# Image 0 in pairs of chunks, a PSUM place and a stage place for its silu, a third stage buffer, and all instruction orders written anew

## The chip, the cores and the metric

The kernel runs on the eight cores of one Trainium2 chip. The batch of 16 images is cut by image: each core has two, image 0 and image 1, and never talks to another core. The metric is the device time in microseconds of the slowest core for one execution. A profile shows one execution on the slowest core; its engines are PE (TensorE), DVE (VectorE), ACT (ScalarE), POOL (GpSimd) and the queue of SP (SyncE), which issues loads and stores.

## The reference, cut to what matters

Two layers, each with a residual. `gn` is a group normalisation over 32 groups of 8 channels and all pixels, without gain.

```python
y  = gn(x)                                   # 16 x 256 x 128 x 128, float32
a  = y[:, :64]                               # four kinds of 16 channels
p  = haar_inverse(dwconv3x3(haar(a)))        # one of the four bands for each kind
y  = concat([p, y[:, 64:]])
x1 = x + silu(y * scale + shift)             # batch norm with given mean and variance
W  = softplus(P) * mask + 1e-3 * eye         # 256 x 256, banded
x2 = x1 + einsum('oi,bihw->bohw', W, gn(x1))
```

The first layer needs the mean and variance of every group of x before any silu; the second needs those of x1 before any product. The residual of the second layer and the normalisation are folded into the weights, so that x2 = lhs * x1 + bias.

## The kernel before, in words

**Data.** The channels of an image are three parts. A is the 64 channels that go through the Haar transform, D the last 64, C the 128 between. A and D put two halves of the picture on the 128 partitions, so each has 8 chunks of 128 x 1024 float32 (512 KB), and C has 16. All 32 chunks of image 0 lie in SBUF at once (45 slots in `xs_all` and `last_c`); image 1 is loaded into spare slots and then into the slots that image 0's products have freed.

**Steps of one image.** `bn` takes batch-norm sums of a chunk in two halves (line 779); in image 0 D's sums are instead taken by ScalarE, `measure_d`, one square and one identity for a chunk (line 606). `stats` and `scales` turn the sums into a scale and a shift for a part: VectorE, a small matmul across the group (line 442), VectorE (a chain of some 14 dependent small steps). `haar` writes the transformed A into a padded tile: a vertical step (line 840, or two instructions on POOL, lines 685 and 687) and one across (line 845). `conv` is 9 tap matmuls on a pair of A chunks (line 436), `edges` corrects its border, `keep` copies image 1's convolutions from PSUM to the tile `u`. `silu_a`, `silu_d`, `silu_c` (lines 581, 590) put silu into a place, `add_*` (lines 885, 891) or an accumulating DMA from POOL, `copy_*` (line 697), adds it to the chunk, `square_*` (lines 612 on ScalarE, 900 on VectorE) sums the squares of x1. `stats2_ad`, `weights_ad`, `stats2_c`, `weights_c` give the weights `lhs`. Then 32 output units: unit e adds a part t (A and D, line 467) and a part c (C, line 475) in one of three PSUM banks (two matmul banks each), `empty` adds the bias on the way to a stage buffer (line 642 on ScalarE, 1017 on VectorE) and SP stores it (line 386). Image 1's operands are split in a high and a low part (`high`, line 633; `low`, line 995), each product being three.

**Places for silu.** In image 0 the silus that VectorE adds use PSUM (the banks mm0 and mm1 in turn), the others three units in SBUF; a silu waits until the one before it in its place has been added.

**Order.** Nothing is scheduled on the chip. Each engine runs a list written out by hand (`ACT_ORDER`, `DVE_ORDER`, `PE_ORDER`, `POOL_ORDER`), in order, and semaphores hold a step until its inputs are there. SP loads image 0's A and D, the softplus weights (three loads into the stage buffers, which are free then), C, image 1's A and two chunks of D; then waits for the weights (`swap`) and for all eight convolutions; then stores unit after unit. After each fourth unit it waits for TensorE and issues up to four loads of image 1:

```python
for e in range(OUTS):
    store(0, e)
    if e % 4 == 2:
        sp.wait_ge(mm_done, e + 2)
        for part, q in LOADS_AFTER[e // 4]:
            load(part, 1, q)
```

## Time and profile before

| | |
|---|---|
| time, median of 3 executions | 357.59 us (357.35 to 360.14) |
| the profiled execution | 357.19 us, span from first to last instruction 355.4 us |
| spans of the eight cores | 343.8 to 355.4 us; the median of either die 350.3 us |
| busy, share of the span | PE 83%, DVE 80%, ACT 66%, POOL 7% |
| DMA | 77.95 MB moved, 219 GB/s in the mean; 34.58 MB read from and 33.55 MB written to HBM |

Busy is the time in which an engine had an instruction in work; it is an average over stages with different limits, so the rows further down go by stretch.

### The profile page before, as it was taken

The numbers are of one execution on the slowest core, as the hardware profiler recorded it, in microseconds if no ns is written. First come the engines' busy times: TensorE is split into PE (matmuls) and PEld (weight loads), VectorE is DVE, ScalarE is ACT, GpSimd is POOL, SyncE is SP. The second block draws the span as 40 slices with busy tenths as digits, with TensorE's granted clock in tenths as the row PEclk, the third lists the DMA queues.
The fourth block names the chain that finished last, engine by engine and source line by source line (L and its number), as shares of the span: only waits on it lengthen the run. The fifth ranks groups of instructions, "written<-read, shape, count | busy, mean of one in ns | idle before, by whom it ended". The sixth has DMA issues, their size and how long they took to land.

```text
span 355.4 us, 3687 instructions; the slowest of 8 cores (343.8 to 355.4 us)
## 1 busy us (share of the span) xinstructions
PE 295.3 (83%) x1148; PEld 153.6 (43%) x1148; DVE 283.2 (80%) x552; ACT 235.2 (66%) x364; POOL 24.3 (7%) x33
## 2 busy tenths in 40 slices
PE   0458686407989599999989849999799999999995
PEld 0223232103434244433433313344477777777773
DVE  5788699699999889897969768999967548575753
ACT  4269999799999233378969877899633653453440
POOL 2321000002321000000000000011000000000000
PEclk9996988957999999999999987999899999999999
DMA  7999999975999536788879772399524353544345
GB/s 181 326 331 325 343 317 346 311 234 97 194 194 183 178 118 181 278 226 308 236 256 290 238 276 80 146 249 209 215 105 174 146 236 125 231 179 177 143 180 209
DMA packets 22163, 77.95 MB, mean 219 GB/s; under 512 B 2432, under 2 KB 3456, under 8 KB 22144
## 3 DMA queue, kind: packets, MB, share of 16 engines
q1 hardware_dynamic: 19552, 68.28, 55.1%
q0 software_dynamic: 2592, 9.44, 14.1%
q8 instruction: 9, 0.15, 0.2%
q14 instruction: 10, 0.08, 0.1%
HBM read 34.58 MB, written 33.55 MB: 192 GB/s over the span
## 4 chain that ended last, share of the span: by engine, by line
PE 44%; DVE 25%; DMA 18%; issue 5%; ACT 4%; SPq 2%; DVEq 0%; ACTq 0%
PE mm L475 20%; PE mm L467 18%; DMA out_x<-stage 11%; DMA xs_all<-in_x 7%; PE mm L436 6%; DVE junk_dve L900 4%; DVE bnst L779 4%; DVE xs_all L891 3%; SPq L381 2%; DVE stage L1017 2%; DVE xs_all L885 2%; ACT stage L642 2%; DVE xs_all L840 2%; DVE small_values L733 1%; DVE xs_all L845 1%
## 5 line engine op out<-in xcount | busy, mean ns | idle before, releaser
L436 PE MATMUL mm<-xs_all,lhs 128*128 128x512 f32 x96 | 51.7, 696 | 21.1 <-DVE xs_all L845 15.5
L779 DVE BATCH_NORM_STATS2 bnst<-xs_all 128x6 f32<-128x512 f32 x100 | 62.1, 680 | 7.4 <-DMA xs_all<-in_x 7.4
L642 ACT ACTIVATE stage<-mm,small_values 128x1024 f32<-128x1024 f32 x32 | 35.3, 1108 | 44.7 <-DMA out_x<-stage 19.4
L467 PE MATMUL mm<-xs_all,lhs 64*128 64x512 f32 x256 | 61.8, 615 | 2.1 <-ACT stage L642 2.1
L633 ACT ACTIVATE parts<-xs_all 128x1024 fp32r<-128x1024 f32 x32 | 32.4, 1050 | 36.8 <-PE mm L467 36.7
L995 DVE TENSOR_TENSOR parts<-xs_all,parts 128x1024 fp32r<-128x1024 f32 x32 | 38.5, 1220 | 20.6 <-ACT parts L633 20.6
L1017 DVE TENSOR_SCALAR stage<-mm,small_values 128x1024 f32<-128x1024 f32 x32 | 40.8, 1281 | 13.3 <-PE mm L475 6.3
L467 PE MATMUL mm<-parts 64*128 64x512 f32 x384 | 50.4, 409 | 0.0
L475 PE MATMUL mm<-parts 128*128 128x512 f32 x192 | 48.5, 401 | 0.0
L612 ACT ACTIVATE junk<-xs_all 128x1024 fp8e4<-128x1024 f32 x42 | 44.1, 1050 | 3.5 <-DVE xs_all L891 1.5
L590 ACT ACTIVATE silu<-xs_all,small_values 128x1024 f32<-128x1024 f32 x34 | 41.8, 1231 | 5.5 <-DVE small_values L827 2.8
L467 PEld LDWEIGHTS mm<-parts 64*128 64x128 f32 x384 | 35.8, 190 | 13.5 <-issue 4.9
L436 PEld LDWEIGHTS mm<-xs_all,lhs 128*128 128x128 f32 x96 | 21.0, 225 | 47.6 <-issue 25.6
L475 PEld LDWEIGHTS mm<-parts 128*128 128x128 f32 x192 | 34.8, 188 | 12.4 <-issue 4.9
L467 PEld LDWEIGHTS mm<-xs_all,lhs 64*128 64x128 f32 x256 | 23.3, 190 | 37.0 <-issue 33.2
L475 PE MATMUL mm<-xs_all,lhs 128*128 128x512 f32 x80 | 37.2, 606 | 1.2 <-DVE lhs L983 1.2
L697 POOL DMA_DIRECT2D xs_all<-silu x15 | 13.1, 876 | 193.8 <-ACT silu L590 193.8
L606 ACT ACTIVATE junk<-xs_all 128x1024 fp8e4<-128x1024 f32 x16 | 16.9, 1057 | 12.7 <-DMA xs_all<-in_x 11.9
L475 PE MATMUL mm<-last_c,lhs 128*128 128x512 f32 x48 | 24.2, 647 | 0.0
L475 PEld LDWEIGHTS mm<-xs_all,lhs 128*128 128x128 f32 x80 | 14.3, 189 | 22.7 <-issue 20.7
L442 PE MATMUL scratch<-small_values,cn 128*128 128x2 f32 x12 | 2.8, 303 | 25.3 <-DVE small_values L800 23.4
L891 DVE TENSOR_TENSOR xs_all<-xs_all,silu 128x1024 f32<-128x1024 f32 x19 | 22.5, 1218 | 1.7 <-ACT silu L590 1.6
(118 smaller groups left out, 283.6 us busy)
## 6 DMA issues: line engine op xcount, KB each, us to landing
out_x<-stage SPq DMA_DIRECT2D x64, 512.0 KB, 2.8
xs_all<-in_x SPq DMA_DIRECT2D x58, 512.0 KB, 12.6
xs_all<-silu POOLq DMA_DIRECT2D x15, 512.0 KB, 5.3
last_c<-in_x SPq DMA_DIRECT2D x6, 512.0 KB, 19.3
last_c<-silu POOLq DMA_DIRECT2D x3, 512.0 KB, 6.0
stage<-in_P_t SPq DMA_DIRECT2D x1, 256.0 KB, 19.4
stage<-in_mask_t SPq DMA_DIRECT2D x1, 256.0 KB, 16.7
stage<-in_eye_t SPq DMA_DIRECT2D x1, 256.0 KB, 16.2
```

The lines of the kernel that those rows point to most:

```text
L436: last = pe.matmul(conv_bank(pb), tap_matrix(tap), cpad[:, pb * BROWS + dy:pb * BROWS + dy + BROWS, dx:dx + QW], start=tap == 0, stop=tap ...
L467: last = pe.matmul(buffer[:, a * HALF:(a + 1) * HALF], lhs_of[lanes, 1 + i, m * P:(m + 1) * P], chunk[lanes, :], start=first and i == 0, s ...
L475: last = pe.matmul(buffer[:, a * HALF:(a + 1) * HALF], lhs_of[:, 0, m * P:(m + 1) * P], chunk, start=first, stop=last_of_unit)
L590: act.activation(silu_unit(name, n, q), chunk_of(part, n, q), ACT.Silu, scale=pas_s[:, n, part:part + 1], bias=pas_b[:, n, part:part + 1], ...
L606: act.activation(junk[:, :], chunk_of(D, n, q), function, saturate=False, accum_out=d_sums[:, k, q:q + 1]).then_inc(d_measured, 1)
L612: act.activation(junk[:, :], at_slot(slot), ACT.Square, saturate=False, accum_out=squares[:, n, column:column + 1]).then_inc(squared_act, 1)
L633: act.activation(in_two(high_tile(j)), halves(LAST, j)[0], ACT.Identity).then_inc(high_ready, 1)
L642: act.activation(stage[:, at % STAGES, :], mm[at % RING][:, :], ACT.Identity, bias=bias[:, n, e % 2:e % 2 + 1]).then_inc(emptied_act, 1)
L779: last = dve.bn_stats(bnst[:, bn_at[part] + 2 * q + h, :], chunk_of(part, n, q)[:, h * HALF:(h + 1) * HALF])
L891: dve.tensor_tensor(x1, x1, silu_unit(name, n, k), ALU.add).then_inc(added_dve, 1)
L995: dve.tensor_tensor(in_two(low_tile(j)), halves(LAST, j)[0], in_two(high_tile(j)), ALU.subtract) \
L1017: dve.tensor_scalar(stage[:, at % STAGES, :], mm[at % RING][:, :], bias[:, n, e % 2:e % 2 + 1], None, ALU.add) \
```

## The change

1. **Pairs.** In image 0 silu, add, copy and square work on two neighbouring chunks at once (128 x 2048): half as many instructions. `silu_a` then works on one convolution pair.
2. **Places.** Image 0's silus have three places of 2048: PSUM (mm0 and mm1 as one tensor, only for silus that VectorE adds), two SBUF units, and the two stage buffers. A step takes the allowed place whose last use lies furthest back. The stage place is free only when `made_weights` has used the raw weights. The third SBUF unit serves as a second place for the vertical step. A square on VectorE writes its products into its silu's place, not into a junk tile.
3. **Statistics.** D's first sums in image 0 are batch-norm sums on VectorE too; `measure_d` is gone (the code for sums by ScalarE and TensorE is there, but no order uses it).
4. **Third stage buffer.** Slot 0 (image 0's first A chunk) becomes a third stage buffer from unit 4 on. The late loads have one slot less: load i waits for (i + 1) // 4 * 4 + 4 units, one by one, in place of groups.
5. **Orders.** All five lists are new, SP's (`SP_ORDER`) included: all A chunks first, the weights' loads further on. POOL does 7 verticals of image 0 and 7 of image 1 (before 4 and none), 5 pair copies of image 0 (before 13 chunks) and 6 of image 1 (before 5).

```diff
-STAGES = 2
+STAGES, MORE_STAGES = 2, 1
+GRAIN = (2, 1)
+SILU_UNITS = 3
...
-    late = [(D, q) for q in range(AFTER_CONV, POS)] + [(C, k) for k in range(PLACES)]
+    late = [(D, q) for q in reversed(range(AFTER_CONV, POS))] + [(C, k) for k in range(PLACES)]
+    left = freed[MORE_STAGES:]
...
 ACT_ORDER = steps("""
+    silu_a0 0 1, exponentials0 0, silu_d0 0, silu_a0 2, silu_d0 1, square_d0 0, square_a0 0 2, silu_d0 2,
+    square_a0 1, silu_c0 0 4, square_d0 2, silu_a0 3, silu_c0 1 6 5, square_c0 4, square_a0 3, silu_c0 7,
+    silu_d0 3, square_d0 1, silu_c0 2, square_c0 5 7, silu_c0 3, square_c0 1 2 0, empty0 0 1 2, silu_a1 0 1 2 3,
...
 DVE_ORDER = steps("""
+    setup0 0, bn_a0 4, haar0 0, bn_a0 7 0 2, haar0 1 2, bn_a0 3 1 5 6, haar0 3 4, stats0 0, bn_d0 1, bn_c0 1,
+    bn_d0 6 3, haar0 5, scales0 0, haar0 6, edges0 0, bn_d0 0 4, haar0 7, edges0 1, bn_c0 6, raw_weights0 0,
+    add_a0 0, bn_d0 7 2 5, add_a0 1, bn_c0 14 4, stats0 1, bn_c0 9, edges0 2, bn_c0 11, scales0 1, bn_c0 0 2,
+    made_weights0 0, bn_c0 13 3, add_d0 0, bn_c0 5, haar1 0, bn_c0 12 7, add_a0 2, bn_c0 15 8 10, stats0 2,
+    haar1 1, scales0 2, add_d0 1, bn_a1 2, haar1 2, edges0 3, haar1 3, add_c0 4, bn_a1 7, add_c0 0, add_a0 3,
+    haar1 4, add_c0 6, square_c0 6, keep1 0, bn_a1 6, haar1 5, bn_a1 4, haar1 6, keep1 1, add_d0 3, square_d0 3,
+    haar1 7, stats2_ad0 0, weights_ad0 0, add_c0 3, square_c0 3, keep1 2, stats2_c0 0, keep1 3, weights_c0 0,
...
+    15 13 12, stats1 2, scales1 2, stats2_ad1 0, add_c1 0 2 1, square_c1 1, add_c1 11, square_c1 11, empty0 24,
+    add_c1 6, square_c1 8 6, empty0 25, add_c1 14, low1 0, empty0 26, add_c1 13, weights_ad1 0, add_c1 4, empty0
+    28, add_c1 7, square_c1 5, empty0 29, square_c1 7, add_c1 9, square_c1 15, low1 1, stats2_c1 0, low1 2,
...
 POOL_ORDER = steps("""
+    vertical0 0 2 3 4 5 6 7, vertical1 0 1 2, copy_d0 2, vertical1 3 5, copy_c0 1, vertical1 6, copy_c0 5 7,
+    vertical1 7, copy_c0 2, copy_c1 8 3 10 12 5 15
...
+SP_ORDER = steps("""
+    load_a0 0 4 7 2 1 3 5 6, load_c0 1, load_d0 1 6 3 4, weights0 0, load_d0 0 5, load_c0 6 14, load_d0 2 7,
+    weights0 1, load_c0 9 4 11 0 15 3, weights0 2, load_c0 13 2 5, load_a1 2 0 6, load_c0 12 7 8 10, load_a1 1 3
+    7 5 4, swap0 0, load_d1 3 1 0 4, store0 0 1, load_d1 6, store0 2, load_d1 2 7 5, store0 3 4 5 6, load_c1 2
+    0, store0 7 8, load_c1 3, store0 9 10, load_c1 4 7 1 5, store0 11 12 13, load_c1 6 10 11 9, store0 14 15 16,
+    load_c1 8 14 15 13 12, store0 17 18 19 20 21 22 23 24 25 26 27 28 29 30 31, store1 0 1 2 3 4 5 6 7 8 9 10 11
...
+def silu_places():
+    places, last_use = {}, {"psum": -3, 0: -2, 1: -1}
+    for at, step in enumerate(SILUS):
+        if step[1] == LAST:
+            places[step] = [t for t in SILUS if t[1] == LAST].index(step) % SILU_UNITS
+            continue
+        allowed = ("psum", 0, 1) if added_by_dve(step) else (0, 1)
+        places[step] = min(allowed, key=lambda place: last_use[place])
+        last_use[places[step]] = at
+    return places
...
+        def stage_of(at):
+            return at % STAGES if at < 2 * STAGES else (at - 2 * STAGES) % (STAGES + MORE_STAGES)
+
+        def stage_buffer(at):
+            b = stage_of(at)
+            return stage[:, b, :] if b < STAGES else at_slot(STAGE_SLOTS[b - STAGES])
...
+                if n and part == D and EARLY_D <= q < AFTER_CONV:
+                    sp.wait_ge(conv_done, IMAGES * PAIRS)
+                elif n and (part, q) in LATE:
+                    sp.wait_ge(mm_done, (LATE.index((part, q)) + MORE_STAGES) // 4 * 4 + 4)
...
             def wait_buffer(*step):
-                before = [t for t in SILUS[:SILUS.index(step)] if silu_at(t) == silu_at(step)]
+                before = [t for t in SILUS[:SILUS.index(step)] if shares(t, step)]
                 if before:
-                    wait_added(act, before[-1])
+                    wait_free(act, before[-1])
+                elif step[1] == LAST:
+                    act.wait_ge(haar_done, IMAGES * POS)
+                elif PLACE_OF[step] == 1:
+                    act.wait_ge(weights_made, 1)
+                elif PLACE_OF[step] == "psum":
+                    act.wait_ge(scales_ready, through(SCALES, "scales", 0, A))
```

By the table `silu_places` the sixteen silus of image 0, in ScalarE's order, take: a0 PSUM, a1 SBUF, d0 stage, a2 PSUM, d1 SBUF, d2 stage, c0 PSUM, c4 SBUF, a3 stage, c1 SBUF, c6 PSUM, c5 stage, c7 SBUF, d3 PSUM, c2 stage, c3 SBUF; d2, c1, c5, c7 and c2 are added by copies.

## Rows read from the trace of the kernel before

**Rows 1.** Busy time by stretch: start:end, length, each engine's busy us (instructions), PE clock, DMA.

```profile
28.00:60.00 32.00, 24.30 (x45) 10.40 (x46) 26.98 (x72) 30.79 (x53) 0.12 (x1) 0.82 1.00 330
60.00:124.00 64.00, 44.26 (x109) 18.91 (x107) 58.53 (x141) 53.97 (x96) 11.40 (x13) 0.89 0.84 205
124.00:212.00 88.00, 80.90 (x273) 33.01 (x274) 74.27 (x139) 59.19 (x92) 0.00 (x0) 0.99 0.74 239
212.00:254.30 42.30, 39.81 (x128) 16.09 (x128) 38.61 (x82) 36.05 (x59) 4.31 (x5) 0.93 0.61 174
254.30:355.40 101.10, 96.65 (x578) 71.29 (x578) 64.27 (x69) 41.80 (x42) 0.00 (x0) 0.98 0.44 177
```

**Rows 2.** The chain of waits that ended last: start us, length us, what.

```profile
56.64 9.71 PE mm L436 x18
...
118.60 1.23 DVE junk_dve L900 x2
...
123.89 1.98 PE mm L475 x4
...
200.43 8.66 DMA xs_all<-in_x
...
211.77 0.59 PE scratch L442 x2
...
226.33 3.63 PE mm L467 x16
...
254.34 0.38 PE scratch L452 x2
...
351.03 1.28 DVE stage L1017
```

**Rows 3.** Waits of TensorE, 120 to 260 us: total us, times, longest.

```profile
PE mm L467 <- ACT stage L642: 2.1, 2, 1.1
```

**Rows 4.** Timeline, runs of equal instructions: start, length of the run, engine, line, count.

```profile
38.74 3.73 ACT L581 ACTIVATE mm<-mm,small_values 128x256 f32<-128x256 f32 x8
...
127.22 11.96 DVE L779 BATCH_NORM_STATS2 bnst<-xs_all 128x6 f32<-128x512 f32 x20
...
218.26 5.76 DVE L891 TENSOR_TENSOR xs_all<-xs_all,silu 128x1024 f32<-128x1024 f32 x5
```

**Rows 5.** Groups by line and form: count | busy us, mean ns | idle before.

```profile
L612 ACT ACTIVATE junk<-xs_all 128x1024 fp8e4<-128x1024 f32 x42 | 44.1, 1050 | 3.5 <-DVE xs_all L891 1.5 <-DMA xs_all<-silu 0.4 <-DVE xs_all L885 0.3
L590 ACT ACTIVATE silu<-xs_all,small_values 128x1024 f32<-128x1024 f32 x34 | 41.8, 1231 | 5.5 <-DVE small_values L827 2.8 <-DVE xs_all L891 2.3 <-DVE xs_all L885 0.4
L891 DVE TENSOR_TENSOR xs_all<-xs_all,silu 128x1024 f32<-128x1024 f32 x19 | 22.5, 1218 | 1.7 <-ACT silu L590 1.6
L900 DVE SCALAR_TENSOR_TENSOR junk_dve<-xs_all 128x1024 fp8e4<-128x1024 f32 x16 | 19.5, 1222 | 0.8
L840 DVE SCALAR_TENSOR_TENSOR xs_all<-xs_all,cn 128x512 f32<-128x512 f32 x9 | 6.7, 744 | 0.0
L845 DVE SCALAR_TENSOR_TENSOR xs_all<-xs_all,cn 128x256 f32<-128x256 f32 x12 | 5.8, 484 | 0.4
```

**Rows 6.** VectorE alone in one set of scales, and in made_weights: stretch, busy, clock, DMA.

```profile
29.41:31.94 2.53, 2.22 (x16) 0.50 1.00 322
89.87:92.51 2.64, 2.56 (x6) 1.00 1.04 194
```

**Rows 7.** DMA issues: count, KB each, median us from issue to landing.

```profile
xs_all<-silu POOLq DMA_DIRECT2D x15, 512.0 KB, 5.3
```

**Rows 8.** Timeline, POOL's additions beside VectorE's steps: start, length, engine, line.

```profile
9.97 1.28 DVE L779 BATCH_NORM_STATS2 bnst<-xs_all 128x6 f32<-128x512 f32 x2
10.61 1.26 POOL L687 TENSOR_TENSOR u<-u,xs_all 128x512 f32<-128x512 f32 x1
...
18.26 1.27 POOL L687 TENSOR_TENSOR xs_all<-xs_all 128x512 f32<-128x512 f32 x1
18.57 1.52 DVE L840 SCALAR_TENSOR_TENSOR u<-xs_all,cn 128x512 f32<-128x512 f32 x1
```

More of the change, by code:

```diff
@@ L138 @@
 """)
 SILUS = [s for s in ACT_ORDER if s[0].startswith("silu")]
+MEASURES = [s for s in ACT_ORDER if s[0].startswith("measure")]
+SUMS = {part: [s for s in PE_ORDER if s[0] == "sums_" + part] for part in "ad"}
+BNS = {(part, n): [s for s in DVE_ORDER if s[:2] == ("bn_" + part, n)] for part in "adc" for n in range(IMAGES)}
 SQUARES_ACT = [s for s in ACT_ORDER if s[0].startswith("square")]
@@ L156, in added_by_dve, with shares, units @@
     return (silu[0].replace("silu", "add"), *silu[1:]) in ADDS_DVE
+def silu_places():
[8 more added lines that the diff above has]
+    return places
+PLACE_OF = silu_places()
+def shares(one, other):
+    def units(step):
+        place = PLACE_OF[step]
+        return {place} if step[1] == LAST else {0: {0, 1}, 1: {"stage"}, "psum": {"psum"}}[place]
+    return bool(units(one) & units(other))
 def through(order, *step):
@@ L257, in build @@
         params_in = sem("params_in")
+        raw_in = sem("raw_in")
+        summed = {part: sem(f"{part}_summed") for part in "ad"}
         weights_in = sem("weights_in")
@@ L359, in wait_added, with wait_free @@
                 engine.wait_ge(added_dve, through(ADDS_DVE, *add))
+        def wait_free(engine, step):
+            square = (step[0].replace("silu", "square"), *step[1:])
+            if square in SQUARES_DVE:
+                engine.wait_ge(squared_dve, through(SQUARES_DVE, *square))
+            else:
+                wait_added(engine, step)
         def wait_emptied(engine, n, e):
@@ new lines, in _ @@
+            sp.dma_start(cn[:, :], params).then_inc(params_in, 16)
+            for step, n, k in SP_ORDER:
+                if step.startswith("load"):
+                    load("adc".index(step[5]), n, k)
+                elif step == "store":
+                    store(n, k)
+                elif step == "swap":
+                    swap()
+                else:
+                    dst, src = ((P_sb, P_t), (mask_sb, mask_t), (eye_sb, eye_t))[k]
+                    sp.dma_start(dst, src.rearrange("(t p) o -> p t o", p=P)).then_inc(weights_in if k else raw_in, 16)
@@ L419, in _, with sums @@
+            for r in range(STAGES + MORE_STAGES):
+                sp.wait_ge(stored[r], 16 * [stage_of(at) for at in range(IMAGES * OUTS)].count(r))
         @block.tensor
         def _(pe):
+            pe.wait_ge(params_in, 16)
+            def sums(part, q):
+                of = SUMS["adc"[part]]
+                pe.wait_ge(x_in[0][part][q], 16)
+                for h in range(2):
+                    last = pe.matmul(sums_bank(part), grp_half, chunk_of(part, 0, q)[:, h * HALF:(h + 1) * HALF],
+                                     start=(of[0][2], 0) == (q, h), stop=(of[-1][2], 1) == (q, h))
+                if of[-1][2] == q:
+                    last.then_inc(summed["adc"[part]], 1)
@@ L528, in _ @@
                     conv(n, k)
+                elif step.startswith("sums"):
+                    sums("adc".index(step[5]), k)
                 elif step == "stats":
@@ L660, in _ @@
                 else:
[L662 to L668 removed]
+                    square("adc".index(step[7]), n, k)
         @block.gpsimd
@@ new lines, in stats @@
+                if chunks < total:
+                    of = [through(MEASURES, *t) for t in MEASURES if t[0][-1] == "adc"[part]]
+                    rest, columns = sm[:, 7, 0:2], measured[:, (0, POS)[part]:(0, POS)[part] + POS]
+                    dve.wait_ge(parts_measured, max(of))
+                    dve.wait_ge(summed["adc"[part]], 1)
+                    if chunks:
+                        small(last)
+                        dve.tensor_scalar(s, s, chunks / total, None, ALU.mult)
+                    dve.tensor_reduce(rest[:, 1:2], columns[:, 0:len(of)], AX.X, ALU.add)
+                    small(dve.tensor_reduce(rest[:, 0:1], sums_bank(part), AX.X, ALU.add))
+                    if chunks:
+                        last = dve.scalar_tensor_tensor(out=s, in0=rest, scalar=1.0 / pixels, in1=s, op0=ALU.mult, op1=ALU.add)
+                    else:
+                        last = dve.tensor_scalar(s, rest, 1.0 / pixels, None, ALU.mult)
```

299 lines of the change are left out of this document (131 added, 168 removed).

## The prediction

> **What bounds the kernel now.** I read the cores first (the spans in the table): both dies have the same median, so one core speaks for all. Then the busy time by stretch [rows 1], with the chain of waits beside it [rows 2]. The reader should see three stages. Up to 123.9 us, when the first C product of image 0 starts, TensorE is often idle and VectorE is the busy engine (58.5 of 64 us in the stretch from 60), ScalarE 54. From 123.9 to 254.3 TensorE multiplies image 0 while image 1 is normalised: one output unit is 1.815 + 1.815 us (half of each 3.63 us pair) and 32 units are 116 us, so some 12 us of these 130 are stalls. From 254.3, when image 1's last statistics reach TensorE, 96.7 of 101.1 us are matmuls: that stage is TensorE's alone, and the change leaves its arithmetic as it is.
>
> In the middle stage the chain shows the order of its last third: the last loads of image 1 (issued up to 200.4, landed at 209.1), their statistics on TensorE at 211.8 [rows 2], then VectorE and ScalarE working off the sixteen C chunks, busy 38.6 and 36.1 of 42.3 us [rows 1], until 254.3. TensorE waited twice, 2.1 us in all, for an output that no free stage buffer could take [rows 3], and once for the statistics.
>
> **The change, part by part.** Unit prices are spacings in a run of equal instructions [rows 4], or means where no run exists [rows 5]. VectorE: half a chunk of batch-norm sums (11.96 - 0.68)/19 = 0.594 us, so a chunk 1.19; an add (5.76 - 1.22)/4 = 1.135 per chunk. No row has 2048 elements. For two-source work of VectorE 512 elements took 0.74 and 1024 took 1.22, so a pair is at least 1.135 + 0.95 = 2.1 and at most 2.27; I take 2.2. For ScalarE, 256 elements cost (3.73 - 0.53)/7 = 0.457 and 1024 cost 1.05 as a square: 0.77 ns an element. A pair is then a square of 1.84, a silu of 2.02, and a silu_a of four times 0.65 = 2.6. The upper end is twice the single one (2.10, 2.46, 3.7). I take the slope, because the two rows bracket such lengths on this engine.
>
> *VectorE up to the last weights of image 0.* Added: D's sums, 8 x 1.19 = 9.5, and four chunks of image 1's A sums, 4.8 (moved ahead of weights_ad0; they were after weights_c0). Adds: 11 pairs, 24.3, for 19 chunks, 21.6: +2.7. Squares: 3 pairs, 6.6, for 9 chunks at 1.22, 11.0: -4.4. Verticals: POOL takes 14 where it took 4, so VectorE does 2 instead of 12 and saves 10 x 0.74 = 7.4 [rows 5]. Sum +5.2 us. So this engine does not get lighter in the front stage.
>
> *ScalarE up to there.* The sixteen measure instructions go, but they lay before the first silu, where nothing else could run. The first silu can come earlier: all eight A chunks are loaded first, at 330 GB/s [rows 1] or 1.6 us each, so the last is in near 19 us (before, D chunks lay between) and VectorE has its A statistics at 23.6. I put the first silu at about 35 (before 38.7 [rows 4]). But the next part waits: silu_d0 0 is given the third place, the stage, and that waits for made_weights, which now stands far down VectorE's order. From the end of setup (9.5) VectorE has ahead of it 24 chunks of sums 28.6, haar 4.7 (8 steps of 0.48, one vertical), two pair adds 4.4, two sets of statistics and scales 6.6 (2.5 each for the scales), the weights 3.3 (2.64 of it made_weights), edges 1.1: 48.7 [rows 5, 6], and 2.3 of holds (below). ScalarE therefore stands from some 44, after the exponentials, to 60.5. Behind that wait are 12 silus, 24.2, two silu_a, 5.2, thirteen squares, 23.9, and a table load of 1.3: 54.6, so 115.1 at the earliest. Walking both orders with their waits adds 5.7: silu_c0 0 waits for C's scales (78 to 81), silu_c0 4, 6 and 5 for adds, and silu_c0 7, square_c0 7 and square_c0 2 for copies. Last square 120.8.
>
> *The copies on POOL.* Five pairs instead of thirteen chunks. A chunk lands in 5.3 us [rows 7]; a pair lies between that and 10.6, and I take the middle, 8, since part of the 5.3 is not transfer. copy_c0 5 now stands behind vertical1 6, copy_c0 2 behind vertical1 7; both verticals end before the silu they would delay.
>
> *End of the front stage.* After the last square come two statistics steps and weights_c0, 4.1 us now (119.8 to 123.9 [rows 2]), with keep1 3 between them 4.3: 125.1. TensorE has by then done one t product more (1.8), so for the work left image 0 stands at 123.5 against 123.9: no gain, no loss. conv1 3 starts when haar1 7 and keep1 1 are done, near 111, and takes up to 9.7 [rows 2], so it hides beside VectorE's last adds.
>
> *SP.* Image 1's D 1 and 0 now stand behind D 3, which waits for all eight convolutions (119): they land by 127 and are first wanted near 135, so nothing. D 6 holds store 2 until four units are done (136), and output 3 is then 1 us later; TensorE is three banks ahead. The other loads go out in smaller groups. C 14, 15, 13 and 12 wait for unit 20, at 195 by the unit price; before, they stood behind store 18, which had no buffer. Third buffer: the two waits of TensorE go, but its slot costs the loads one slot, so four chunks, not three, come last.
>
> *Middle stage.* Last issue near 197, landing 8.7 later as now: 205.7 against 209.1, -3.4. From there VectorE has one add and one output fewer (10 and 5, not 11 and 6): -1.1 and -1.2. ScalarE's list there is the same length. TensorE would finish image 0 near 240 and wait, so the end of VectorE's list decides: 254.3 - 3.4 - 2.3 = 248.6, and 101.1 more: 349.7. The end itself (last output, one store, 351.0 to 355.4 [rows 2]) is unchanged.
>
> **A resource that the change leans on.** Ten more verticals run on POOL. The trace shows what they do to VectorE: a haar step that takes 0.74 us took 1.52 when a POOL add began 0.3 us before it, and it ended 0.6 us after that add [rows 5, 8]; sums, which have one source, took their usual 1.28 for two halves beside another POOL add. In the walk four or five such holds lie on VectorE's path, in A's statistics, A's and C's scales, made_weights and one add: 4.2 us, contained above. The Trainium skill (GPSIMD Engine Reference, section Key points) says that GpSimd shares its SBUF interfaces with VectorE, with contention for VectorE instructions that have two SBUF inputs. By that rule the saving of 7.4 is given back wherever VectorE runs adds, haar or small steps; the row agrees for the one step it shows, and what share of the 14 collide no row tells. By the row's one hold, 0.8, for each of 14, it would be 11 us.
>
> **Rivals.**
> 1. *POOL holds VectorE throughout (slower).* Place: haar0 5 to scales0 2 and the adds behind haar1. Price: 14 POOL additions of 1.27 [rows 8] = 17.7, less the 4.2 counted: +13.5, so 351.9 + 13.5 = 365.4. It decides from about 9.5 us of holds beyond mine. For it: VectorE has no slack in that stage, and verticals start just when a haar ends and two-source work follows. Against: 36 chunks of one-source sums lie among them, and five pair adds take one source from PSUM. Chance 0.10.
> 2. *The last loads come as late as now.* Four chunks wait for unit 20 instead of three, stores compete, and 209 stays: only -2.3, 355.3 at the median. For it: loads took 8.7 us beside stores. Against: the queue was free earlier than store 18 let it. Chance 0.20.
> 3. *The front stage shortens too.* VectorE's list without idle time ends at 119.3, if squares and copies are never late: -5.8 more, 346. For it: ScalarE loses a third of its work. Against: ScalarE's wait for the stage place. Chance 0.15.
> 4. *Pairs save nothing on ScalarE*, so the change does not do what it says: 12 x 0.44 + 13 x 0.26 = 8.7 us more behind 60.5; 360. Chance 0.05.
>
> **How the numbers follow.** The profiled execution took 357.19 with a span of 355.4, so 1.8 lie around it; the median is 357.59. Forecast: span 349.7, execution 351.5, and with the same 0.4 to the median 351.9; chance 0.50, its own range 348 to 356 (holds and waits a few us either way). Slow copies (10.6 us) move the last square by about 4: 356, and with as many us of holds again as I counted it would be over 358. Range 345.5 to 358.5: it holds the forecast, rivals 2 and 3 and the bounds of the copies, and leaves out rival 1 and most of 4. One per cent, which is what a measurement here can tell, is 3.6 us. Faster than 354.0: 0.43 of the forecast, 0.14 of rival 3, 0.03 of rival 2: 0.60. Within: 0.06, 0.01, 0.16, 0.03 of rival 4, 0.03 of rival 1: 0.29. Slower: 0.11.
>
> **What would show it.** In the changed profile: the first silu near 35 and a gap of ScalarE from about 44 to 60 ended by made_weights; image 0's first C product within 3 us of 126; squares of 2048 elements at 1.84; TensorE with no wait for a stage output; the last load of image 1 landing near 206; last statistics near 248.6, and 101 us after it. I am wrong if the first product comes after 131 (rival 1, or copies), if the gap of ScalarE is missing (rival 3), or if the last loads land past 208 (rival 2).

## The result, and the profile after

The changed kernel takes **352.68 us** (median of 4 runs, 352.25 to 353.03) against 357.47 of the kernel before (4 runs, 355.08 to 360.14): a ratio of 0.986, 95% interval 0.982 to 0.990. The prediction said 351.9, so the time came out as forecast. The road to it did not: image 0's front stage and the last loads came later than forecast, the last stage came out shorter, and these misses nearly cancelled, which is luck. Times and ratios here and below leave out the few executions in which some cores ran in a slower state of the clock.

The first view is the busy time by stretch of the changed kernel's slowest core, as in [rows 1]: start and end, length, busy us of each engine (instructions), TensorE's granted clock as a share of 2.4 GHz, share and rate of the DMAs.

```profile
28.00:60.00 32.00, 25.84 (x54) 11.02 (x53) 31.02 (x72) 10.69 (x13) 4.18 (x4) 0.89 1.00 327
60.00:128.60 68.60, 42.32 (x102) 17.98 (x102) 60.87 (x122) 57.34 (x59) 18.62 (x17) 0.80 0.58 140
128.60:210.70 82.10, 79.79 (x272) 33.45 (x268) 67.77 (x129) 59.99 (x94) 0.00 (x0) 1.00 0.80 273
210.70:252.10 41.40, 35.55 (x125) 14.37 (x125) 36.41 (x80) 37.48 (x58) 5.16 (x6) 1.00 0.73 205
252.10:350.90 98.80, 94.20 (x578) 72.31 (x578) 58.05 (x64) 47.66 (x47) 0.00 (x0) 0.98 0.45 181
```

The five stretches are: ScalarE's gap, the rest of the front stage, image 0's products until image 1's C statistics, the work on the last C chunks, TensorE's last stage. The last stage is 98.8 us where [rows 1] had 101.1, with the same 578 matmuls.

ScalarE's timeline of the front stage (start, length, form; in brackets the idle time before it and what ended it) shows the first steps of the forecast:

```profile
32.76 1.28 ACT L669 ACT_TABLE_LOAD   x1 [26.11 <-DVE mm L971]
34.06 2.76 ACT L669 ACTIVATE mm<-mm,small_values 128x512 f32<-128x512 f32 x4
...
60.56 1.28 ACT L678 ACT_TABLE_LOAD   x1 [17.04 <-DVE wt L855]
61.85 2.09 ACT L678 ACTIVATE stage<-xs_all,small_values 128x2048 f32<-128x2048 f32 x1
...
63.95 2.73 ACT L669 ACTIVATE mm<-mm,small_values 128x512 f32<-128x512 f32 x4
...
68.67 1.91 ACT L702 ACTIVATE junk<-xs_all 128x2048 fp8e4<-128x2048 f32 x1
...
81.69 2.06 ACT L678 ACTIVATE mm<-xs_all,small_values 128x2048 f32<-128x2048 f32 x1 [2.86 <-DVE small_values L920]
...
102.43 2.10 ACT L678 ACTIVATE silu<-last_c,small_values 128x2048 f32<-128x2048 f32 x1 [1.48 <-DMA xs_all<-silu]
...
120.81 1.91 ACT L702 ACTIVATE junk<-xs_all 128x2048 fp8e4<-128x2048 f32 x1
```

Behind the first table load the first silu starts at 34.06 (forecast 35). The gap ends at 60.56, released by made_weights (forecast 60.5). A square of a pair is 1.91, a silu 2.09, a silu_a 2.73. The last square starts at 120.81 and ends at 122.7; the forecast had it done at 120.8.

Behind it, TensorE's timeline is the first place where the forecast goes wrong:

```profile
113.53 0.39 PE L523 MATMUL scratch<-small_values,cn 128*128 128x4 f32 x2 [1.94 <-DVE small_values L1014]
113.78 7.09 PE L512 MATMUL mm<-xs_all,lhs 128*128 128x512 f32 x12
120.71 2.74 PE L512 MATMUL mm<-xs_all,u 128*128 128x512 f32 x6
123.38 1.99 PE L543 MATMUL mm<-xs_all,lhs 64*128 64x512 f32 x8
125.30 0.39 PE L528 MATMUL scratch<-small_values,cn 128*128 128x2 f32 x2
125.61 3.70 PE L543 MATMUL mm<-xs_all,lhs 64*128 64x512 f32 x16
129.24 1.50 PE L534 MATMUL bias_scratch<-small_values,wt 128*128 128x1 f32 x12
130.60 5.40 PE L551 MATMUL mm<-xs_all,lhs 128*128 128x512 f32 x12
```

conv1 3 (L512) does not hide: stats2_ad0 (L523) stands ahead of it in TensorE's list, waits until 113.5 for VectorE, and TensorE is still convolving at 123.4. C's second statistics (L528), ready on VectorE at 123.4, come at 125.3, behind it and behind the first t product. The first C product (L551) starts at 130.6; forecast 126.5.

**Eight cores.** The time is that of the slowest core. This table has, for the eight cores of each profiled execution, the mean start of two matmuls that end a stage, the spans, and the mean time from the second matmul to the end:

| kernel | image 0, C's second statistics | image 1, last statistics | span, mean | span, slowest | last stage |
|---|---|---|---|---|---|
| before | 118.9 | 248.6 | 350.0 | 355.4 | 101.5 |
| changed | 122.5 | 249.8 | 348.0 | 350.9 | 98.2 |

The mean core gets to its last stage 1.2 us **later** than before, and gains 3.3 in it: -2.0. The slowest core gains 4.5, more than the mean, because the cores lie closer together: 343.8 to 355.4 before, 345.1 to 350.9 after. Over all runs told here, the fastest and the slowest core are 9 to 10 us apart with the kernel before and 5.2 with the changed one.

### The profile page after: what moved, and what is told of

It is laid out like the page before. It is cut to its first block and busy times, and to the rows that moved or that the text cites. A ratio compares the mean times of both kernels' runs of the same rounds, so it can differ in the third digit from the quotient of the medians.

```text
span 350.9 us, 3547 instructions; the slowest of 8 cores (345.1 to 350.9 us)
## 1 busy us (share of the span) xinstructions
PE 288.9 (82%) x1148; PEld 154.2 (44%) x1148; DVE 277.6 (79%) x524; ACT 217.2 (62%) x279; POOL 40.3 (11%) x46
## 5 line engine op out<-in xcount | busy, mean ns | idle before, releaser
L865 DVE BATCH_NORM_STATS2 bnst<-xs_all 128x6 f32<-128x512 f32 x116 | 71.9, 682 | 5.1 <-DMA xs_all<-in_x 5.0
L512 PE MATMUL mm<-xs_all,lhs 128*128 128x512 f32 x96 | 52.5, 706 | 26.1 <-DVE xs_all L938 24.2
L543 PE MATMUL mm<-xs_all,lhs 64*128 64x512 f32 x256 | 59.3, 602 | 0.8 <-DVE stage L1106 0.8
L731 ACT ACTIVATE stage<-mm,small_values 128x1024 f32<-128x1024 f32 x27 | 29.8, 1106 | 32.2 <-PE mm L551 22.9
L551 PE MATMUL mm<-parts 128*128 128x512 f32 x192 | 46.6, 397 | 0.0
L702 ACT ACTIVATE junk<-xs_all 128x1024 fp8e4<-128x1024 f32 (+1 forms) x34 | 45.1, 1325 | 1.4 <-DVE xs_all L984 0.2
L512 PEld LDWEIGHTS mm<-xs_all,lhs 128*128 128x128 f32 x96 | 21.1, 227 | 53.4 <-issue 50.4
L678 ACT ACTIVATE silu<-xs_all,small_values 128x1024 f32<-128x1024 f32 (+1 forms) x28 | 37.9, 1354 | 10.8 <-DVE xs_all L984 6.0
L551 PEld LDWEIGHTS mm<-parts 128*128 128x128 f32 x192 | 35.2, 188 | 10.4 <-issue 1.4
L543 PEld LDWEIGHTS mm<-xs_all,lhs 64*128 64x128 f32 x256 | 23.4, 187 | 34.1 <-issue 31.2
L551 PE MATMUL mm<-xs_all,lhs 128*128 128x512 f32 x80 | 36.1, 601 | 0.0
L1106 DVE TENSOR_SCALAR stage<-mm,small_values 128x1024 f32<-128x1024 f32 x17 | 21.8, 1281 | 14.5 <-PE mm L543 9.0
L984 DVE TENSOR_TENSOR xs_all<-xs_all,silu 128x1024 f32<-128x1024 f32 (+1 forms) x21 | 28.7, 1372 | 3.5 <-ACT silu L678 3.5
L551 PE MATMUL mm<-last_c,lhs 128*128 128x512 f32 x48 | 22.7, 610 | 2.0 <-DVE stage L1106 1.9
L551 PEld LDWEIGHTS mm<-xs_all,lhs 128*128 128x128 f32 x80 | 14.7, 190 | 19.6 <-issue 19.6
L512 PE MATMUL mm<-xs_all,u 128*128 128x512 f32 x48 | 21.9, 592 | 0.0
L781 POOL DMA_DIRECT2D xs_all<-silu x7 | 6.0, 863 | 129.9 <-ACT silu L678 129.9
```

The source lines that it names most:

```text
L512: last = pe.matmul(conv_bank(pb), tap_matrix(tap), cpad[:, pb * BROWS + dy:pb * BROWS + dy + BROWS, dx:dx + QW], start=tap == 0, stop=tap ...
L543: last = pe.matmul(buffer[:, a * HALF:(a + 1) * HALF], lhs_of[lanes, 1 + i, m * P:(m + 1) * P], chunk[lanes, :], start=first and i == 0, s ...
L551: last = pe.matmul(buffer[:, a * HALF:(a + 1) * HALF], lhs_of[:, 0, m * P:(m + 1) * P], chunk, start=first, stop=last_of_unit)
L678: act.activation(silu_unit(name, n, q), tile_of(part, n, q), ACT.Silu, scale=pas_s[:, n, part:part + 1], bias=pas_b[:, n, part:part + 1], ...
L702: act.activation(junk[:, 0:GRAIN[n] * CHUNK], x1, ACT.Square, saturate=False, accum_out=squares[:, n, column:column + 1]).then_inc(squared ...
L731: act.activation(stage_buffer(at), mm[at % RING][:, :], ACT.Identity, bias=bias[:, n, e % 2:e % 2 + 1]).then_inc(emptied_act, 1)
```

## The experiments

All twelve were timed beside the kernel before; its median was 358.6 for the first four, 357.6 for the next four, 357.8 for the pair after them and 356.6 for the last pair. None was timed beside the changed kernel, so a difference from it of 2 us or less is not clear of what these medians differ by. The table has the medians, and from the profiled executions (one for each kernel) the same means over eight cores as above.

| run | time | ratio to before, 95% | C's second | last statistics | last stage |
|---|---|---|---|---|---|
| a_alternate | 357.82 | 0.995 to 1.001 | 122.3 | 250.1 | 102.2 |
| f_before_runs | 369.42 | 1.024 to 1.038 | 120.0 | 250.8 | 110.5 |
| b_stats_first | 356.09 | 0.989 to 0.997 | 122.3 | 254.0 | 98.2 |
| c_weights_early | 351.15 | 0.975 to 0.986 | 120.3 | 248.7 | 98.2 |
| d_vertical_dve | 353.55 | 0.979 to 0.990 | 123.5 | 251.3 | 98.8 |
| e_two_stages | 375.23 | 1.040 to 1.052 | 122.9 | 266.3 | 101.2 |
| g_d_elsewhere | 360.82 | 1.005 to 1.011 | 129.4 | 259.4 | 98.3 |
| h_two_places | 370.29 | 1.027 to 1.038 | 139.4 | 267.3 | 98.6 |
| k_half_d | 350.84 | 0.971 to 0.992 | 120.1 | 248.6 | 97.9 |
| l_a3_early | 350.23 | 0.969 to 0.987 | 119.1 | 246.7 | 98.5 |
| m_short_three | 370.89 | 1.029 to 1.046 | 122.7 | 264.4 | 102.5 |
| o_short_two | 382.37 | 1.060 to 1.077 | 123.3 | 275.1 | 102.3 |

### Why the last stage is shorter

In the kernel before, image 1's products go in runs of two units of one kind; the change makes most of them runs of three to five. Put back:

```
-PE_ORDER: product_t1 1 2, bias_sums1 0, product_c1 0 1 3 2, product_t1 4 3, ...
+PE_ORDER: product_t1 1 2, product_c1 0, bias_sums1 0, product_c1 1 2, result1 3 4 5 6 7 ... 31
```

> The changed kernel, with image 1's products from `product_t1 1 2` on in the order of the kernel before: t and c products alternate in runs of two units. After the change the stretch from image 1's last statistics (252.1 us) to the end is 98.8 us, before it was 101.1. Theory (TensorE pays for each change between 64-row and 128-row products): by the spacings of the trace after, 1.36 us a unit and 0.24 a change in image 1, so with about twice as many changes the stretch is 101.0 and the span 353. Rival (the shorter stretch comes from the third stage buffer, or from VectorE and ScalarE emptying in another order): the stretch stays at 98.8 within 0.4.

The time went from 352.68 to 357.82, which cannot be told from the kernel before (ratio 0.995 to 1.001): without this one order nothing is left of the gain. The last stage grew by 4.0. TensorE's timeline, first of the changed kernel, then of this one (t products are 64*128, c products 128*128):

```profile
282.13 4.40 PE L543 MATMUL mm<-parts 64*128 64x512 f32 x36
286.46 5.76 PE L551 MATMUL mm<-parts 128*128 128x512 f32 x24
292.15 5.76 PE L543 MATMUL mm<-parts 64*128 64x512 f32 x48
```

```profile
264.80 3.04 PE L540 MATMUL mm<-parts 64*128 64x512 f32 x24
267.76 3.04 PE L548 MATMUL mm<-parts 128*128 128x512 f32 x12
270.73 3.04 PE L540 MATMUL mm<-parts 64*128 64x512 f32 x24
...
346.10 3.01 PE L548 MATMUL mm<-parts 128*128 128x512 f32 x12 [1.13 <-DVE parts L1082]
```

From start to start, a run of two units takes 2.967, of three 4.33, of four 5.69. So one more unit of the same kind costs 1.36, and the rest, 2.967 - 2 x 1.36 = 0.24, is paid at each change of kind. From 264.5 on the changed kernel does 57 units in 16 runs; in runs of two, 57 units take 84.6 us instead of the 82.0 that they took: 2.6 of the 4.0. The rest are waits at both ends of the stage, such as the 1.13 above. The theory holds, and its price was a little low because waits came on top. The Trainium skill (TensorEngine Tiling (Array Packing), section Key Properties) says that changing the tiling mode drains TensorE; the trace agrees in that each change costs time, here 0.24 us.

Do long runs alone help the kernel before? Its `product_t1 1 2, product_c1 0, ...` got the changed kernel's order:

```
-PE_ORDER: product_t1 1 2, product_c1 0, bias_sums1 0, product_c1 1 2, result1 3 4 5 6 7 ... 31
+PE_ORDER: product_t1 1 2, bias_sums1 0, product_c1 0 1 3 2, ..., product_t1 24 25, result1 26 27 28 29 30 31
```

> The kernel before, with nothing changed but image 1's products from `product_t1 1 2` on, which take the longer runs of the changed kernel (the last six units `result1` as before). Theory (changes between 64-row and 128-row products): the last stretch falls from 101.1 to about 99, the whole from 357.5 to 355.4. Rival (what emptied the banks, or the third buffer, was behind it): 101.1 stays, the time within 0.3 us of before; or, with only two stage buffers and the outputs asked for in another order, TensorE waits more and it is slower.

The last stage grew by 9 us: long runs are worth nothing where the engines that feed and empty them keep the old order. TensorE's waits in it on the slowest core (total, times, longest) are mostly for low parts that VectorE made too late:

```profile
PE mm L477 <- DVE parts L997: 5.6, 4, 2.6
PE mm L469 <- DVE stage L1019: 1.1, 3, 0.7
```

### The end of the front stage

```
-PE_ORDER: conv1 3, product_t0 0, stats2_c0 0, product_t0 1 2, bias_sums0 0
+PE_ORDER: conv1 3, stats2_c0 0, product_t0 0 1 2, bias_sums0 0
```

> The changed kernel with TensorE's `stats2_c0 0` ahead of `product_t0 0`. In the trace after, VectorE has C's second statistics ready at 123.4 us and TensorE takes them at 125.3, behind the first t product; weights_c0 is done at 128.6 and the first C product starts at 130.6. Theory 1 (this order is 1.9 us of the front stage's miss, and the front stage still sets the end): statistics at 123.4, weights_c0 about 126.7, first C product 128.7, span 349 (-1.9). Theory 2 (the loads and the lists of VectorE and ScalarE in the middle stage set when image 1's last statistics come; TensorE has slack there): weights_c0 comes as much earlier, but image 1's last statistics come less than 0.7 us earlier and the span moves by under 0.7. Theory 3: `product_t0 0` is only put behind the wait and the first C product stays at 130.6.

None of the three foresaw a slower kernel: it is 3.4 us slower than the changed one. Theory 3 is nearest, as the first C product stays where it was (130.95 on the slowest core, 130.60 in the changed kernel). The slowest core:

```profile
122.23 0.38 PE L528 MATMUL scratch<-small_values,cn 128*128 128x2 f32 x2 [2.14 <-DVE small_values L1014]
122.55 7.12 PE L543 MATMUL mm<-xs_all,lhs 64*128 64x512 f32 x24
129.59 1.50 PE L534 MATMUL bias_scratch<-small_values,wt 128*128 128x1 f32 x12
```

TensorE now stands 2.1 us where it had done a product, and after that its three t products took 7.0 us where the same three took 5.6 in the changed kernel (1.92 and 3.63): the granted clock was 0.80 in the 8.5 us behind the stand. On the mean of the cores C's second statistics are at 122.3, where the changed kernel has 122.5, the product of the bias sums moves from 126.5 to 128.8, and image 1's last statistics come 4.1 later. What was taken for a loss of 1.9 us is one only on the slowest core of one execution: on the other seven TensorE took the statistics within 0.1 us of their being ready. Of the 4.1 only 2.3 are there at the bias sums. The slowest cores of the two kernels start their first C product within 0.4 us of each other and their last statistics 3.3 apart (252.1 and 255.4), so the rest arises in the middle stage; its cause is open.

```
-DVE_ORDER: bn_c0 0 2, made_weights0 0, bn_c0 13 3
+DVE_ORDER: made_weights0 0, bn_c0 0 2, bn_c0 13 3
```

> The changed kernel with VectorE's `made_weights0 0` ahead of the sums `bn_c0 0 2`, that is 2.4 us earlier. In the trace after, ScalarE stands until made_weights is done (60.56 us), and the prediction put everything of the front stage behind that. Theory 1 (ScalarE's gap decides): ScalarE's list runs 2.4 us earlier, last square at 120.3 for 122.7, span -2 or so. Theory 2 (VectorE's list decides, since silu_c0 waits for C's scales, which stay where they are: ScalarE waited 2.9 us for them): the earlier start is lost in a longer wait for scales0 2, the last square moves by under 0.8 us and the span by under 0.8.

351.15, 1.5 us less than the changed kernel, though the intervals of the two ratios overlap; the front is 2.2 earlier, the last statistics 1.1. ScalarE of the slowest core:

```profile
56.75 1.28 ACT L678 ACT_TABLE_LOAD   x1 [13.20 <-DVE wt L855]
...
79.03 2.06 ACT L678 ACTIVATE mm<-xs_all,small_values 128x2048 f32<-128x2048 f32 x1 [3.12 <-DVE small_values L920]
```

Its gap ends 3.8 earlier, not 2.4 (3.0 on the mean of the cores). The edit moved more than the order: in the changed kernel made_weights' last three steps take 2.64 us beside a vertical of POOL that starts at 57.46, and here, done before POOL's vertical starts at 57.00, they take 1.19. That is the other 1.4, and by it and by a wait for silu_d0 0 of 1.1 us that is gone VectorE has C's scales 2.7 earlier too, although nothing of theirs was moved. The last square starts 2.6 earlier, so theory 1's outcome came. But ScalarE's gap and VectorE's list both got shorter, so the run does not show alone which of the two was the bound.

### POOL's verticals

```
-POOL_ORDER: ..., vertical1 0 1 2, copy_d0 2, vertical1 3 5, copy_c0 1, vertical1 6, copy_c0 5 7, vertical1 7, copy_c0 2
+POOL_ORDER: ..., copy_d0 2, copy_c0 1, copy_c0 5 7, copy_c0 2
```

> The changed kernel with image 1's seven vertical steps back on VectorE (POOL keeps image 0's and the copies). Seven steps of 0.74 us are 5.2 us more on VectorE between 57 and 107 us. Theory 1 (the prediction's count: POOL's verticals are worth more than they hold): image 0's last statistics 3 to 5 us later, the span +3 to +5. Theory 2 (rival 1, and the rule of the Trainium skill's GPSIMD Engine Reference, Key points: contention gives the saving back): VectorE's add of a pair, the small steps of the scales and made_weights are no longer held, the front stage is as long as now within 1 us or shorter, and the pair adds that began with a vertical show 2.2 all the same. Theory 3: VectorE has that much idle time there (4.8 us of waits) and the span does not move while its waits shrink.

353.55: 0.9 more than the changed kernel, the front 0.9 later; the intervals overlap. VectorE's groups by form from 28 to 124 us (count, busy us, mean ns), first changed, then this one:

```profile
L817 DVE SCALAR_TENSOR_TENSOR small_values<-small_values 128x1 f32<-128x1 f32 x15 | 4.0, 286 | 0.4
L855 DVE SCALAR_TENSOR_TENSOR wt<-stage 64x256 f32<-64x256 f32 x2 | 1.9, 954 | 0.0
L855 DVE SCALAR_TENSOR_TENSOR wt<-stage 128x256 f32<-128x256 f32 x1 | 0.8, 795 | 0.0
```

```profile
L816 DVE SCALAR_TENSOR_TENSOR small_values<-small_values 128x1 f32<-128x1 f32 x15 | 3.0, 218 | 0.4
L854 DVE SCALAR_TENSOR_TENSOR wt<-stage 64x256 f32<-64x256 f32 x2 | 0.8, 417 | 0.0
L854 DVE SCALAR_TENSOR_TENSOR wt<-stage 128x256 f32<-128x256 f32 x1 | 0.4, 425 | 0.0
```

Of 7 x 0.74 = 5.2 us, the small steps give back 1.0 and made_weights' last three 1.4: the same instructions were longer beside POOL's verticals. Another 2.5 is idle time that VectorE had before the add of D's last pair and now works through. So the holds of rival 1 are there, at some 0.35 us for a vertical and not 0.8, and they with the slack make the moved verticals worth about 1 us. The rule of the Trainium skill (GPSIMD Engine Reference, Key points), contention where VectorE reads two SBUF inputs, shows in these two-source steps; the sums (one source) take 680 ns in both kernels.

### The third stage buffer and the third silu place

```
-return at % STAGES if at < 2 * STAGES else (at - 2 * STAGES) % (STAGES + MORE_STAGES)
+return at % STAGES
```

> The changed kernel with outputs going through two stage buffers again (the third one's slot stays unused, loads and all orders as they are). The kernel before lost 2.1 us of TensorE to outputs without a buffer. Theory 1 (the prediction's price): TensorE waits 2 us more in image 0, loads that wait for its units come as much later, span +2. Theory 2 (long runs of one kind finish two or three outputs within one run, which two buffers cannot take, as the kernel before with the long runs showed with its 111.6 us in the last stage): the last stage grows from 98.8 us to about 105 and the span by 6 to 12. Theory 3 (that kernel's loss lay in the order in which VectorE and ScalarE empty, not in the buffers): under 1 us.

**22.6 us slower.** All three theories were too small, and theory 2 had the wrong place: 16.5 of it lie ahead of the last statistics, 3 in the last stage; the rest is that the slowest core lies further above the mean. TensorE's waits from 126 to 271 us on the slowest core, and the stretch up to image 1's C statistics (it ends at 226.8 in place of 210.7):

```profile
PE mm L551 <- ACT stage L731: 9.9, 4, 4.1
PE mm L551 <- DVE stage L1106: 7.4, 2, 4.1
...
126.20:226.80 100.60, 86.93 (x271) 34.78 (x269) 66.95 (x128) 58.42 (x91) 0.00 (x0) 0.93 0.68 220
```

The prediction priced the buffer at the two waits, 2.1 us together, that the kernel before shows [rows 3]. Those are what was left with orders made for two buffers. With the orders of the changed kernel two buffers make TensorE wait 19 us for outputs, where three make it wait 4.2, and image 1's C statistics, which need the last loads, come 16 us later.

```
-allowed = ("psum", 0, 1) if added_by_dve(step) else (0, 1)
+allowed = ("psum", 0, 1) if step == SILUS[0] else (0, 1)
```

> The changed kernel with PSUM as a silu place for image 0's first silu alone; all others alternate between the two SBUF places, so a silu waits until the add (and the square, where VectorE squares) of the silu two before it is done. Theory 1 (the third place carries the front stage): ScalarE waits for adds, the last square of image 0 comes 3 us later or more, span +3 or more. Theory 2 (ScalarE's waits for scales and copies decide and places are seldom short): last square within 1 us of 122.7 and the span within 1.

17.6 us slower, nearly all of it in the front stage (+16.9). ScalarE's waits from 55 to 142 us:

```profile
ACT silu L678 <- DMA xs_all<-silu: 6.6, 1, 6.6
ACT stage L678 <- DVE xs_all L984: 5.4, 1, 5.4
ACT stage L669 <- DVE xs_all L984: 4.2, 1, 4.2
```

In the changed kernel it waits 1.5 for a copy and never for an add there. A pair's copy takes 7 to 9 us to land, and adds stand behind other work in VectorE's list: with two places a silu waits for the copy or add of the silu two before it. So in these lists the pairs need the place in PSUM; the prediction counted pairs by their shorter instructions alone. The kernel before had silus in PSUM as well, in two banks of 1024, so the run prices the place and not the change; lists written for two places were not tried.

### All first statistics on VectorE

```
-ACT_ORDER: silu_a0 0 1, exponentials0 0,
+ACT_ORDER: measure_d0 1 6 3 4 0 5, silu_a0 0 1, measure_d0 2 7, exponentials0 0,
-PE_ORDER: conv0 0, stats0 0, conv0 1 2, stats0 1
+PE_ORDER: conv0 0, stats0 0, conv0 1, sums_d0 1 6 3 4, conv0 2, sums_d0 0 5 2 7, stats0 1
 DVE_ORDER: without bn_d0
```

> The changed kernel with D's first statistics of image 0 not by VectorE: ScalarE squares D's chunks 1, 6, 3, 4, 0 and 5 ahead of its first silu and 2 and 7 behind the second, TensorE sums them after its second and third convolution. VectorE loses 8 x 1.19 = 9.5 us and gets two reductions of about 0.7. Theory 1 (VectorE's list ahead of made_weights sets the front stage): made_weights done about 8 us earlier, near 52, ScalarE's gap ends there, and as far as the list behind it follows (C's scales too move up) image 0's first C product comes 4 to 8 us earlier, the span -4 to -8. Theory 2 (from there ScalarE waits for C's scales and for C's loads, which come no earlier than 64): first C product 1 to 3 us earlier, span -1 to -3. Theory 3: the squares delay ScalarE's exponentials and TensorE's third convolution as much as VectorE saves: no change within 1.

8.1 us slower. VectorE, free of 9.5 us of sums, then stood 10.72 for TensorE, whose second sums lay behind the third convolution and ended at 55.5:

```profile
55.57 0.16 DVE L887 TENSOR_REDUCE small_values<-squares 128x1 f32<-128x8 f32 x1 [10.72 <-PE bias_scratch L491]
```

None of the theories had this wait, and the run says nothing on VectorE's list. So half of D, whose sums TensorE finishes in time, on top of c_weights_early:

```
+ACT_ORDER: measure_d0 1 6 3 4, silu_a0 0 1, exponentials0 0,
+PE_ORDER: conv0 1, sums_d0 1 6 3 4, conv0 2, stats0 1
+DVE_ORDER: made_weights0 0, bn_c0 0 2      without bn_d0 1 6 3 4
```

> The changed kernel with made_weights ahead of `bn_c0 0 2` (as in the run of that edit alone, 351.15 us) and four of D's eight chunks (1, 6, 3, 4) squared by ScalarE ahead of its first silu and summed by TensorE between its second and third convolution, so that no sum stands behind a convolution that VectorE's list needs first. In the run with all eight elsewhere VectorE stood 10.7 us for TensorE's last sums, which came after the third convolution. VectorE loses 4 x 1.19 = 4.8 us and gets about 0.9. Theory 1 (VectorE's list ahead of made_weights and of C's scales sets the front stage): made_weights about 53 us for 57, C's scales 4 us earlier, first C product 3 to 4 us earlier than in the run with made_weights early alone, about 347.5 in all. Theory 2 (TensorE's third convolution, 7 us later, or C's loads, which come until 64, hold the list): no more than 1 us better than 351.15, or worse.

350.84, 0.3 better than c_weights_early: theory 2. ScalarE's gap ends no earlier than there (56.9 and 56.8 on the mean of the cores), because VectorE gives the time back in waits for TensorE, which is still at its first two convolutions. VectorE's waits from 20 to 80 us on the slowest core:

```profile
DVE small_values L905 <- PE scratch L517: 2.9, 2, 2.6
DVE mm L964 <- PE mm L511: 1.7, 1, 1.7
```

So the sums of these four chunks cost nothing that can be measured where they stand. What the other four cost, and whether a shorter list of VectorE behind those convolutions would move the end, no run shows.

Then ScalarE's stand for C's scales was filled:

```
-ACT_ORDER: square_a0 1, silu_c0 0 4, square_d0 2, silu_a0 3, silu_c0 1
+ACT_ORDER: square_a0 1, silu_a0 3, silu_c0 0 4, square_d0 2, silu_c0 1
 DVE_ORDER: edges0 3 ahead of stats0 2, add_a0 3 ahead of add_c0 0 and add_c0 4
```

> The same, and ScalarE's `silu_a0 3` ahead of `silu_c0 0` (with VectorE's edges and add for it moved up too), which puts 2.75 us of work into the 3.1 us that ScalarE stands for C's scales. Theory 1 (ScalarE's list with its waits sets the last square, as its 57 of 65 busy us say): last square and first C product 2 to 2.7 us earlier than without this edit, span -2. Theory 2 (VectorE's list, busy 61 of 69 us there, sets the end): under 0.7.

350.23; the front 1.0 and the last statistics 1.9 earlier on the mean of the cores, between the two theories. It is the fastest of all that ran: 2.2% below the kernel before (interval 1.3 to 3.1%) and 2.5 us below the changed kernel's median, with which it was not timed side by side.

### Runs and buffers together

The last two runs put the products of both images into the order before, with three and with two buffers:

```
 m_short_three
-PE_ORDER: product_t0 0, stats2_c0 0, product_t0 1 2, bias_sums0 0, product_c0 0 1 2, stats1 0, ...
+PE_ORDER: product_t0 0, stats2_c0 0, product_t0 1, product_c0 0, bias_sums0 0, product_c0 1, result0 2 3 4, ...
 o_short_two: that, and return at % STAGES
```

> The changed kernel with the products of both images in the order of the kernel before (runs of two units of one kind), three stage buffers as in the change. With the next run it makes a square of four together with the changed kernel (long runs, three buffers: 352.7) and the run with two buffers (long runs: 375.6). Theory 1 (long runs are worth the changes between 64-row and 128-row products that they save, 0.2 us each, and nothing else): the last stage +4 as in the run with image 1's products alone put back, image 0 another 1 to 2: about 358. Theory 2 (VectorE and ScalarE empty in an order made for the long runs, so that short ones also make TensorE wait in image 0): 362 or more.

> The same, with two stage buffers. Theory 1 (two buffers are too few only for long runs, which finish two to four outputs close together): without long runs the third buffer is worth the 2 us that the prediction gave it, 1 to 4 us above the kernel with short runs and three buffers. Theory 2 (the third buffer carries the middle stage whatever the runs, because TensorE's waits for buffers hold back the units for which the last loads wait): 10 us or more above it, and the spans of the cores lie 9 us or more apart, where with three buffers they lie 5 to 6 apart.

The first is 18 us slower than the changed kernel. Short runs explain the last stage (+4.3, as in a_alternate), but 14.6 lie ahead of the last statistics. The older order also has image 1's statistics at other places among the products, and VectorE's and ScalarE's lists do not fit them. VectorE, then TensorE, of its slowest core:

```profile
145.24 0.29 DVE L901 TENSOR_SCALAR small_values<-scratch 128x1 f32<-128x1 f32 x1 [10.15 <-PE scratch L513]
153.25 3.78 PE L538 MATMUL mm<-xs_all,lhs 64*128 64x512 f32 x8 [6.13 <-DVE stage L1101]
```

A's statistics of image 1 come at 144.9 instead of 135.8; VectorE stands for them, empties no bank meanwhile, and TensorE stands for VectorE. Two buffers cost 11.5 on top, inside theory 2's price, though the cores lie 7.8 apart there, not 9 (the runs' mean). So the third buffer carries the middle stage with short runs as well, in lists written for three. How much of a buffer's worth is left when the lists are written for two was not tried; the kernel before, at 357.5, is the one such point.

**The spread of the cores** goes with the buffers. Over all runs, the fastest and slowest core lie 4.6 to 6.3 us apart in the ten kernels with three buffers, and 7.8 to 11.6 in the four with two (before, f, e, o). In both pairs of runs that differ by the buffer alone it goes the same way (5.2 and 11.6, 5.6 and 7.8). That the third buffer evens out the cores' different waits is likely from this; how it does so was not taken apart further.

## Why the prediction came out, step by step

- **Right: ScalarE's start and its gap** (34.1 and 60.6, forecast 35 and 60.5). Moving made_weights moved the end, as it should if the gap is the bound, though that run also shortened VectorE's list.
- **Right: pair prices and copies.** Squares 1.91 (1.84), silus 2.09 (2.02), silu_a 2.73 (2.6), VectorE's pair add 2.20 from start to start (2.2). The landing of a pair's copy, forecast 8:

```profile
xs_all<-stage POOLq DMA_DIRECT2D x2, 1024.0 KB, 7.2
xs_all<-silu POOLq DMA_DIRECT2D x1, 1024.0 KB, 9.0
last_c<-stage POOLq DMA_DIRECT2D x1, 1024.0 KB, 8.9
```

- **Missed: "conv1 3 ... hides beside VectorE's last adds", weights_c0 at 125.1.** The last square ended 1.9 late. The forecast had conv1 3 start near 111, when its inputs are done, and left out that stats2_ad0 stands ahead of it; it started at 113.8 and took 9.6 us (forecast: up to 9.7), at a granted clock of 0.83. It and the t product behind it held C's statistics another 1.9, on this core alone, and weights_c0 was done at 128.6. On the mean core C's statistics are 3.7 later than before, and the bias sums, ahead of which both kernels have done three products, 2.1 later, where "no gain, no loss" was forecast.
- **Missed: the last loads at 205.7.** They landed at 208.1 (209.1 before); VectorE's last sums of C wait for them:

```profile
208.09 1.29 DVE L865 BATCH_NORM_STATS2 bnst<-xs_all 128x6 f32<-128x512 f32 x2 [0.18 <-DMA xs_all<-in_x]
```

  The text named 208 as the sign of rival 2, and for this step rival 2 came. A part of the front's delay went into it: SP waited 6.1 us for TensorE's units ahead of the last four loads and issued them from 197.3, where 195 was forecast. From there VectorE's list is 41.3 us (210.7 to 252.1) against 42.6, -1.3 where -2.3 was forecast. Last statistics 252.1, forecast 248.6.
- **Missed: "TensorE with no wait for a stage output".** It waits three times, 4.2 us in all, and all of it behind 227 us, where VectorE empties the banks between its adds:

```profile
PE mm L543 <- DVE stage L1106: 2.3, 2, 1.5
PE mm L551 <- DVE stage L1106: 1.9, 1, 1.9
```

- **Missed, the other way: "101.1 us more".** The last stage was taken as unchanged because its arithmetic is. The diff regroups TensorE's order as well, and that was costed at nothing. It is worth 2.3 us on the slowest core and 3.3 on the mean one.
- **Missed: what the third buffer and the PSUM place are worth.** The buffer was priced at 2.1 us, the PSUM place only through its condition. Taking either away from the finished kernel, with its lists left as they are, costs 18 to 23 us.
- **Missed: "one core speaks for all".** The dies have the same median (350.3), but all rows were read from the slowest core, 5.4 us above the mean of its cores. Part of the slowest core's gain of 4.5 is that the changed kernel's slowest core lies 2.9 above its mean.

The sum on the slowest core: +3.5 at the last statistics and -2.3 in the last stage make a span of 350.9 for 349.7: the number is right because two misses of opposite sign nearly cancel, one of which was not in the forecast at all. Rival 1 (POOL's holds, 13.5 more) did not come: holds were some 0.35 us a vertical. Rival 3's front and rival 4's pairs did not come either.

## What to carry to other kernels

A resource is not priced by the waits that it removes from a kernel whose orders were made without it: ask which orders become possible with it, and price those. Where a diff reorders one engine's list, cost the order itself (changes of instruction shape, and where small steps for other engines lie among long ones); moved statistics cost 10 us and more here. And where the time is that of the slowest of several cores, read the same event on all of them before costing a step from one.

## What the hardware showed that was not expected

- TensorE pays for a change between 64-row and 128-row matmuls: 0.24 us in image 1's products (1.36 a unit), and 0.20 in image 0's (runs of two, three and four units take 3.63, 5.35 and 7.06 from start to start, 1.72 a unit).
- A short stand of TensorE can cost more than itself: after 2.14 us without work the three t products of b_stats_first took 7.0 us instead of 5.6, at a granted clock of 0.80 over the stretch. In the changed kernel conv1 3, after 1.94 us without work, took 9.6 us at 0.83, where it took 7.8 in the kernel before.
- The holds of VectorE by POOL are in steps of 128 x 1 elements too: fifteen of them took 286 ns on the mean beside seven verticals and 218 without (one of the fifteen took 1.11 us, beside POOL's addition at 79.41).
